# A split tile's second part: VectorE subtracts it out instead of ScalarE casting it

**Profiler page.** How to read it: one execution, slowest core, us unless ns; L and a number is a source line. 1 busy time by engine, 2 the same in 40 slices (tenths; PEclk the granted TensorE clock), 3 DMA queues, 4 the chain that set the end, 5 groups by cost and what they waited for, 6 DMA issues and landing times.

```text
span 1048.4 us, 21612 instructions
## 1 busy us (share of the span) xinstructions
PE 939.5 (90%) x6329; PEld 650.4 (62%) x6388; DVE 641.3 (61%) x2632; ACT 280.2 (27%) x780; POOL 741.3 (71%) x775
## 2 busy tenths in 40 slices
PE   0799999999999998888789999999988987999976
PEld 0688888777777777667544455665444564444654
DVE  6898898888888874778561222483122374122487
ACT  8334443443433420234230000252000253000011
POOL 6477777777777777777617777584777776777773
PEclk9999999999999999988789999998999999999996
DMA  6133333333333333567545555573555676555685
GB/s 169 51 104 100 101 101 103 100 100 104 101 100 105 101 104 106 153 183 223 179 149 156 154 159 148 150 234 113 157 158 159 173 231 219 164 158 158 196 238 171
DMA packets 68967, 152.86 MB, mean 146 GB/s; under 512 B 15110, under 2 KB 38896, under 8 KB 68898
## 3 DMA queue, kind: packets, MB, share of 16 engines
q0 software_dynamic: 41616, 121.49, 41.0%
q1 hardware_dynamic: 27282, 30.49, 8.8%
HBM read 130.69 MB, written 21.23 MB: 145 GB/s over the span
## 4 chain that ended last, share of the span: by engine, by line
PE 58%; POOL 14%; DMA 10%; issue 8%; DVE 7%; DVEq 1%; ACT 1%; POOLq 0%; ACTq 0%
PE psW L1358 11%; POOL rows L602 9%; PE psA L1481 9%; PE psW L1481 8%; PE psG L1358 7%; PE psA L1351 7%; DMA rows<-hp_d,src 6%; PE psA L1377 6%; POOL rows L587 5%; PE psH L1457 2%; PE psG L1457 2%; DMA rows<-x_in,stage 2%; DMA rows<-x_in,src 1%; PE psG L1392 1%; PE psW L1392 1%
## 5 line engine op out<-in xcount | busy, mean ns | idle before, releaser
L602 POOL DMA_INDIRECT rows<-hp_d,src x357 | 344.4, 965 | 148.2 <-issue 96.6
L555 POOL DMA_INDIRECT rows<-x_in,stage x296 | 291.2, 984 | 106.1 <-issue 69.5
L1481 PE MATMUL psA<-A,hp 128*128 128x512 bf16 x863 | 203.0, 379 | 2.1 <-issue 0.2
L642 ACT CAST hp<-psA 128x400 bf16<-128x400 f32 x280 | 124.1, 495 | 213.1 <-PE psA L1351 114.4
L1358 PEld LDWEIGHTS psG<-W,rows 128*128 128x128 f32 x592 | 136.2, 330 | 35.7 <-issue 13.3
L1358 PEld LDWEIGHTS psW<-W,rows 128*128 128x128 f32 x592 | 137.2, 330 | 30.0 <-issue 14.6
L1358 PE MATMUL psG<-W,rows 128*128 128x32 f32 (+1 forms) x592 | 137.5, 398 | 2.9 <-DMA rows<-x_in,stage 1.8
L1358 PE MATMUL psW<-W,rows 128*128 128x32 f32 (+1 forms) x592 | 136.2, 395 | 2.1 <-DMA rows<-x_in,stage 2.0
L1481 PEld LDWEIGHTS psA<-A,hp 128*128 128x128 bf16 x900 | 82.2, 98 | 86.5 <-issue 0.4
L1377 PE MATMUL psA<-W,acc 128*128 128x256 f32 x396 | 123.0, 443 | 10.7 <-DVE acc L1252 3.6
L1252 DVE TENSOR_TENSOR acc<-acc,psG 128x128 f32 x90 | 26.0, 289 | 154.7 <-PE psG L1457 148.0
(11 more groups left out here) (187 smaller groups left out, 1129.0 us busy)
## 6 DMA issues: line engine op xcount, KB each, us to landing
hp_d<-hp SPq DMA_DIRECT2D x75, 192.0 KB, 2.7
rows<-hp_d,src POOLq DMA_INDIRECT x357
rows<-x_in,stage POOLq DMA_INDIRECT x296
x_d<-ring SPq DMA_DIRECT2D x25, 128.0 KB, 2.1
ring<-x_d SPq DMA_DIRECT2D x25, 128.0 KB, 4.0
ring<-x_in SPq DMA_DIRECT2D x24, 128.0 KB, 3.4
out<-ring SPq DMA_DIRECT2D x24, 128.0 KB, 3.5
rows<-x_in,src POOLq DMA_INDIRECT x95, 3.0
```

The source lines that it names most:

```text
L555: pool.indirect_dma_start(row_slot(p, k), None, x, bass.IndirectOffsetOnAxis(ap=stage[:, at:at + 1], axis=0)).then_inc(S[0]["landed"][p][b ...
L602: pool.indirect_dma_start(rows[:, row_of(n, k), :], None, hp_d[(f - 1) % 2], bass.IndirectOffsetOnAxis(ap=column, axis=0)).then_inc(r["lan ...
L642: nc.scalar.copy(share_a[:, b * BC + c, :], bank).then_inc(s_evac, 1)
L1481: last = mm(psD(g, h), hp[:, t, part, h * P:(h + 1) * P], A[:, t, g * GC:(g + 1) * GC], start=t == 0 and part == 0, stop=t == NT - 1 and p ...
```

**Old kernel.**

| | before |
|---|---|
| median of 3 runs | 1046.55 us (1046.03 to 1047.42) |
| profiled execution, its own time | 1051.61 us |
| its span | 1048.4 us |
| TensorE busy | 939.5 us (90%) |
| VectorE busy | 641.3 us (61%) |
| ScalarE busy | 280.2 us (27%) |
| GpSimd busy | 741.3 us (71%) |
| mean granted TensorE clock | 0.964 |

**Reference program.**

```python
def l0(h, sym_norm, W, b, src, dst):
    hw = jnp.matmul(h, W)
    msg = hw[src] * sym_norm[:, None]
    agg = jax.ops.segment_sum(msg, dst, num_segments=n_nodes)
    return jax.nn.relu(agg + b)

def l1(x, W, b, src, dst):
    ...
    for i in range(3):
        h = h * out_norm[:, None]
        h = jax.ops.segment_sum(h[src], dst, num_segments=N)
        h = h * in_norm[:, None]
        h = h @ W[i] + b[i]
        if i < 2:
            h = jax.nn.relu(h)
    return h

x = _layernorm(x + l0(x, edge_weight, W0, b0, src, dst), axis=-1)
x = _layernorm(x + l1(x, W1, b1, src, dst), axis=-1)
```

**Patch.** ScalarE no longer casts the remainder to the second part. VectorE writes the second part itself, as the scaled value minus the first part with a bfloat16 output, just ahead of the float32 remainder that it made before from the same two inputs. The third part waits for both. ScalarE keeps, in phase 0, the clearing of the accumulator.

```diff
                     m = t - 2
-                    if not last and 0 <= m < NT:
+                    if f == 0 and 0 <= m < NT:
                         act.wait_ge(s["rem"], m + 1)
-                        nc.scalar.copy(hp[:, m, 1, :], vv[:, m % 4, :]).then_inc(s["mid"], 1)
-                        if f == 0:
-                            nc.scalar.copy(acc[:, :, m * P:(m + 1) * P],
-                                           zcol[:, 0:1].unsqueeze(2).to_broadcast([P, HALVES, P])
-                                           ).then_inc(S[1]["clear"], 1)
+                        nc.scalar.copy(acc[:, :, m * P:(m + 1) * P],
+                                       zcol[:, 0:1].unsqueeze(2).to_broadcast([P, HALVES, P])
+                                       ).then_inc(S[1]["clear"], 1)
...
                         dve.wait_ge(s["vhi"], t + 1)
+                        vec.tensor_tensor(hp[:, t, 1, :], vv[:, k, :], hp[:, t, 0, :],
+                                          ALU.subtract).then_inc(s["mid"], 1)
                         vec.tensor_tensor(vv[:, k, :], vv[:, k, :], hp[:, t, 0, :],
                                           ALU.subtract).then_inc(s["rem"], 1)
                     t = step - 3
                     if not last and 0 <= t < NT:
                         k = t % 4
                         dve.wait_ge(s["mid"], t + 1)
+                        dve.wait_ge(s["rem"], t + 1)
                         vec.tensor_tensor(hp[:, t, 2, :], vv[:, k, :], hp[:, t, 1, :],
                                           ALU.subtract).then_inc(s["low"], 1)
```

**Forecast.** In the tails VectorE, GpSimd's gathers and TensorE were taken to limit in turn; plus 1.5 us (phase 0), 1.0 (ends of phases 1 and 2) and 0.5 (middle of tails) gave plus 3.0, 1049.5 us, range 1045.8 to 1054.5.

**Outcome.** Change in run time: +0.47%.

The changed kernel takes 1052.71 us (median of 40 runs, 1047.09 to 1058.03) where the kernel before takes 1047.29 us (median of 40 runs beside them). The ratio is 1.0047, with a 95% interval of 1.0034 to 1.0061: slower by 4.9 us, 3.6 to 6.4. The ratio compares means, so it is not the ratio of the medians, and one execution of the kernel before, of 1130.81 us, is left out of it. The other executions of the kernel before lie between 1042.19 and 1055.26 us, so the difference of two profiled executions (spans 1048.4 and 1050.5 us) is no measure of the change. In what follows the ratios tell the size, and the traces tell the place.

A forecast was written before the change was run, and what follows sets the result against it.

The forecast's parts named there:

- That 0.33 us a tile, 25 us in all, is added, and most of it hides: Tails of phases 0, 1 and 2: a VectorE subtract adds about 0.33 us a tile, 25 us, mostly falling into idle time.
- Phase 0, plus 1.5 us: Phase 0, 486 to 512 us: eight tiles add 2.6 us to nearly full VectorE; TensorE catches up part, leaving plus 1.5 us.
- Ends of phases 1 and 2, 0.5 us each: Last burst of tiles: added subtracts of about 1 us, half hidden in ScalarE waits, open gathers 0.5 us later each time.
- 0.5 us for the middle of the tails: Middle of the tails of both hops: delayed accumulator adds cost 0.5 us.
- The handovers to ScalarE even out: Last tile of phases 1 and 2: two or three VectorE starts of 0.33 us replace 0.89 us through ScalarE, even.
- The strongest way to the other side: VectorE's idle time absorbs all added work; the shorter chain opens gathers 0.25 us earlier each time: 1046.0 us, no own chance.

**Why the prediction was right.**

The forecast was slower by 3.0 us, 1049.5 us, for the added VectorE work; the measured ratio of 1.0047 is 4.9 us (3.6 to 6.4). So the way and the mechanism came as forecast, while the sum is below the whole interval of the measured difference. The main cause is the added VectorE operation itself, one subtract a tile, about 0.33 us from start to start, in stages in which VectorE is nearly full or lies on the way to the next gathers. This is shown from three sides: with the operation added and ScalarE's cast kept as well the kernel was 0.79% slower (0.52 to 1.07); with the cast gone and one VectorE operation a tile less than in the changed kernel, so as many as before, the ratio was 0.9995 (0.9975 to 1.0016); with another 10.6 us of such operations in the two hops it was 0.9% slower again.

- **That 0.33 us a tile, 25 us in all, is added, and most of it hides.** Right. VectorE's busy time rose by 23.5 us in the profile, the starts are 0.31 to 0.34 us apart, and about a fifth, 4.9 us, shows in the time. The Trainium skill, page "VectorE: DVE Perf Modes", section "The TRN2 errata — SBUF-src ops pay a fixed extra latency per instruction", gives (N+151)/0.96 ns for a float32 tensor_tensor add of N elements, measured at 512 and 2048; an estimate from it for N = 256 is 424 ns. The trace's median for the remainder in the hops is 415 ns, near it; in a row such operations start closer together than that, and the start distance is what an added one costs.
- **Phase 0, plus 1.5 us.** The forecast was that VectorE, nearly full there, falls behind and catches up in part. The mechanism is as forecast: in two stretches of 13 us VectorE is busy for 12.38 and 12.39 us, where it was for 12.38 and 11.41 before, and from tile 0 to tile 19 the evacuations take 89.2 us in the mean of three executions with the added operation and 87.5 in the mean of eight without, though the two sets overlap. The tile rate was misread: in the trace before a tile came every 3.7 us, seven in the 26 us, and not every 3.2 us, so the added work there is 2.3 us and not 2.6. With the change in phase 0 alone the kernel took 1048.49 us against 1045.27, a ratio of 1.0028 (1.0007 to 1.0048), 0.7 to 5.0 us. The size of the term is inside that interval.
- **Ends of phases 1 and 2, 0.5 us each, and 0.5 us for the middle of the tails, 1.5 us for both hops.** Here the sum was mis-sized. With the change in the two hops alone the ratio was 1.0053 (1.0035 to 1.0070) and, on another chip, 1.0032 (1.0007 to 1.0056): 5.5 and 3.4 us instead of 1.5, which the first interval excludes and the second does not. The forecast counted one run of three or four added subtracts at the end of a hop, half of it hidden in waits for ScalarE. For the last three tiles that is what came: 0.43 us in the chain of waits at the end of phase 2, three subtracts of 1.01 us less 0.58 us of handovers. What it left out is the three tiles ahead of them. Their added subtracts stand ahead of the last accumulator add, for which TensorE's last weight matmuls wait, and there nothing is hidden: 1.01 us more. In the profiled execution TensorE also ran those matmuls at 1.2 GHz, 0.95 us more, but that is no fixed part of the cost: with the change in the hops alone they took 1.13 us in one execution and 1.91 us in another, and phase 2 was 165.9 us long in both, against 161.7 to 163.7 without the added operation.
- **The handovers to ScalarE even out.** Nothing speaks against it: the kernel without the cast and without an added operation ran as before, within 2.6 us to the faster side and 1.7 us to the slower. At the end of phase 2 its trace has 2.41 us from the last evacuation to the last third part, where 2.99 were, so two handovers less are worth 0.58 us at one end; that is too little to show in the ratio.
- **The strongest way to the other side, 1046.0 us**, asked for VectorE's idle time to take in all of the added work. VectorE's share of 61% over the span looked like room, but in the tails the added operations stand in program order ahead of adds and third parts that TensorE and the gathers wait for, and a later idle time gives nothing back to those. About four fifths of the added 25 us were taken in, not all of it.

What stays open: whether the parts add up (phase 0 alone and hops alone give 0.60 to 0.81% against 0.47% for both, with intervals that allow a sum), and how the cost in the hops divides between the middle tiles and the last. With the added operation in the last eight tiles of the hops alone the ratio was 1.0012 (0.9989 to 1.0036), in the first seventeen alone 0.9981 (0.9959 to 1.0004), both on the chip where the whole of the hops gave 1.0032; neither half shows it. With two more operations in eight tiles, the last ones or ones of the middle, it was 1.0123 and 1.0122. So added VectorE time is passed on at both places when the dose is large. In the traces with the third operation in every tile of both hops, 2.6 and 2.8 us of the mean difference lie between the last gather of a phase and the first of the next, and 0.5 and 0.4 us in the stream of gathers ahead. With both engines writing, the time lies 0.3 points above the change, which would be the worth of ScalarE's relief once VectorE is loaded, but the intervals overlap. Not tested is why the stretch from the last third part of phase 2 to the first gather that reads it was 1.1 us longer in the changed kernel's profile. A part of it may be chance of the execution: the 2.58 us before are the shortest of all traces, other kernels without the added operation in the last tiles have 2.75 to 3.13 us, and those with it 3.05 to 3.82 us.

**What to carry to other kernels.**

Moving an operation from an engine with room to one with a fair average load is charged by the load of the stage, not of the span: look at that engine's windows where it works in bursts, and count every moved operation that stands in program order ahead of what another engine waits for. Taking work off an engine with room brings little; here 22 us less on ScalarE were worth under 2.6 us. Where executions of one kernel lie over 1% apart (1042.19 to 1055.26 us), a dozen of them can't tell the halves of a 0.5% effect apart; put in a larger dose instead. Before a difference between two traces is called the change's, look whether other executions with the same work show it too: the trace before was at one edge of its kind in phase 0.

**What the runs showed of the hardware.**

- VectorE overlaps operations in a row: three subtracts over 128x256 of 0.39 to 0.41 us each started 0.31 and 0.34 us apart, at 483.87, 484.18 and 484.52 us of one execution. The Trainium skill, page "VectorE: DVE Perf Modes", section "The DRAIN you can't avoid", says that the next operation does not start until the pipe is empty, and then that a next operation that is not held starts earlier. The trace agrees with the second sentence: each next one started before the one ahead had ended.
- The length of phase 0 goes with TensorE's clock in one stretch. In the profile before, TensorE was busy for 7.56 of 13 us in 499 to 512 us, and in the next 13 us the granted clock was 0.50 (1.2 GHz) with TensorE busy all the time; that phase took 143.1 us. In the six executions with 0.79 or more in the second stretch and the same VectorE work the phase took 137.6 to 139.9 us. That the clock is the cause is not shown: in one of the long executions (144.1 us, clock 0.72) TensorE was busy for only 8.40 of the 13 us, so in that one the clock alone does not account for the length.
- How long TensorE idled just before a group of matmuls does not tell the clock that the group gets. At the end of phase 2 the same four weight matmuls took 1.13 us behind a wait of 2.36 us and 2.07 us behind one of 2.30 us. The Trainium skill, page "TensorE: Matmul & The Clock Gate", section "What's actually happening", has the two levels of 1.2 and 2.4 GHz, which the two durations fit, and says that the default state is the throttled one and activity releases it; no run here separates what made the clock fall.
